# Reasoning stage: template products and mixing weight prepared inside the memory read, block-only coupling products, maximum and shift read from PSUM

## The diff under test

A class `Templates` owns the small buffers, and its steps are called from `memory_read`. Squares and norm run on VectorE after the normalised tiles. GpSimd takes the power -1/2, ahead of its `add_bias` list. Products and fold run between VectorE's first groups of four tiles. `exp`, `weigh` and `share` run once inside the memory read's main loop; sigmoid is built from exp, add and reciprocal. In `reasoning`, the 128 x 128 coupling product becomes four 32 x 32 products, one region of PSUM per group of four tiles, and the maximum and the subtraction read that region; the copies are gone. The fold's matmul and its copy come first in their lists.

```diff
 (memory_read)
@@ gpsimd
+            rotations.invert(pool)
             in_stages(k, (0, add_bias))
@@ scalar
-            in_stages(k, (0, parts), (3, spread_attn), (1, square), (3, exps), (4, spread_gated))
+            in_stages(k, (0, parts), (3, spread_attn), (1, square), (3, exps), (3, lambda t: rotations.exp(act) if t == 0 else None), (4, spread_gated))
@@ vector
-            for n in range(0, T, 4):
+            rotations.negate(dve)
+            rotations.square(dve)
+            while_waiting = (lambda: None, lambda: rotations.unit(dve), lambda: rotations.fold(dve), lambda: None)
+            for n, prepare in zip(range(0, T, 4), while_waiting):
+                prepare()
...
-            in_stages(k, (2, attend), (1, alpha), (3, shift), (5, add), (4, share))
+            in_stages(k, (2, attend), (1, alpha), (3, shift), (5, add), (4, share), (5, lambda t: rotations.weigh(dve, p_tok) if t == 0 else None),
+                      (6, lambda t: rotations.share(dve) if t == 0 else None))
 (reasoning)
@@ tensor, couple(t)
-                if t >= 2:
-                    pe.wait_ge(copied.sem, copied.after(t - 1))
-                for c in range(NC):
-                    last = pe.matmul(ps[:, 1 + t % 2, 0:P], HT[:, t % 2, c, :], HT[:, t % 2, c, :], start=(c == 0), stop=(c == NC - 1))
+                g, n = t // NT, t % NT
+                if n == 0 and g >= 2:
+                    pe.wait_ge(shifted.sem, shifted.after(g - 1))
+                for b in range(4):
+                    rows = slice(32 * b, 32 * b + 32)
+                    for c in range(NC):
+                        last = pe.matmul(ps[rows, 1 + g % 2, 32 * n:32 * n + 32], HT[:, t % 2, c, rows], HT[:, t % 2, c, rows],
+                                         start=(c == 0), stop=(c == NC - 1))
@@ tensor, order
-            pe.matmul(ps[:, 5, 0:T * 32], w["blocks"][:, :], QE...).then_inc(q_in.sem, 1)
-            turn(0)
-            pe.wait_ge(ab_ready.sem, ab_ready.after(1))
             for c in range(NC):
                 last = pe.matmul(ps[0:C, 6, c * P:(c + 1) * P], w["wet"][:, c * C:(c + 1) * C], AB[:, :], start=True, stop=True)
             last.then_inc(folded.sem, 1)
+            turn(0)
+            pe.matmul(ps[:, 5, 0:T * 32], w["blocks"][:, :], QE...).then_inc(q_in.sem, 1)
@@ scalar
-            act.activation(beta[:, :], beta[:, :], ACT.Sigmoid).then_inc(sigmoid_ready.sem, 1)
-            act.wait_ge(norm2_ready.sem, norm2_ready.after(1))
-            act.activation(nrm[:, :], nrm[:, :], ACT.Sqrt).then_inc(norm_ready.sem, 1)
-            spread_h(0)
             act.wait_ge(folded.sem, folded.after(1))
             act.copy(ENC[0:C, :, K:3 * K], ps[0:C, 6, 0:2 * P]).then_inc(z_ready.sem, 1)
+            spread_h(0)
@@ vector
-            def templates():
...
-            def diagonal(t):
-                dve.wait_ge(coupled.sem, coupled.after(t + 1))
-                for b in range(4):
-                    rows = slice(32 * b, 32 * b + 32)
-                    last = dve.tensor_copy(CP[rows, t, :], ps[rows, 1 + t % 2, rows])
-                last.then_inc(copied.sem, 1)
             def shift(g):
                 cp, x = CP[:, of(g), :], top[:, of(g)]
-                dve.wait_ge(copied.sem, copied.after(NT * g + NT))
-                link(dve.tensor_reduce(x, cp, AX.X, ALU.max))
-                dve.tensor_tensor(cp, cp, x.unsqueeze(2).broadcast_to([P, NT, 32]), ALU.subtract).then_inc(shifted.sem, 1)
+                c = ps[:, 1 + g % 2, 0:NT * 32].rearrange("p (t m) -> p t m", m=32)
+                dve.wait_ge(coupled.sem, coupled.after(NT * g + NT))
+                link(dve.tensor_reduce(x, c, AX.X, ALU.max))
+                dve.tensor_tensor(cp, c, x.unsqueeze(2).broadcast_to([P, NT, 32]), ALU.subtract).then_inc(shifted.sem, 1)
...
-            link(dve.tensor_scalar(q_tok...)); dve.tensor_tensor(QE...)
-            templates()
-            dve.wait_ge(sigmoid_ready.sem, sigmoid_ready.after(1))
-            link(dve.tensor_scalar(beta[:, :], beta[:, :], -1.0, None, ALU.mult))
-            in_stages(k, (1, diagonal), (1, group(shift)), (3, group(change_of_p)), (4, group(features)), (11, pair(add)))
+            in_stages(k, (1, group(shift)), (3, group(change_of_p)), (4, group(features)), (11, pair(add)))
```

More of the change, by code:

```diff
@@ L2466, in complex_memory @@
         p_tok = sb("p_tok", [P, k.T])
-        with ExitStack() as inner:
-            memory_read(k, inner, H1, p_tok, fold, roots)
         H2 = sb("h2", [P, k.T, D])
-        with ExitStack() as inner:
-            reasoning(k, inner, H1, H2, p_tok)
+        with ExitStack() as prepared:
+            rotations = Templates(k, prepared)
+            with ExitStack() as inner:
+                memory_read(k, inner, H1, p_tok, fold, roots, rotations)
+            with ExitStack() as inner:
+                reasoning(k, inner, H1, H2, p_tok, rotations)
@@ L2472, in complex_memory, with __init__, negate, share @@
         with ExitStack() as inner:
             routed_experts(k, inner, H2, ahead)
-def memory_read(k, mem, H1, p_tok, fold, roots):
+class Templates:
+    def __init__(self, k, mem):
+        self.k = k
+        sb = lambda name, shape: mem.enter_context(k.nc.sbuf_tensor(f"a2_{name}", shape, F32))
+        self.sq, self.norm, self.prod, self.g = sb("pc_sq", [32, 4, 32]), sb("pc_norm", [32, 2]), sb("pc_prod", [32, 4, 32]), sb("g", [32, 4])
+        self.A4, self.AB = sb("a4", [32, 4, 2, 32]), sb("ab", [64, P])
+        self.q_tok, self.QE = sb("q_tok", [P, T]), sb("q_eye", [P, T, 32])
+        self.squared, self.inverted = k.landing("pc_squared"), k.landing("pc_inverted")
+        self.negated, self.exped = k.landing("beta_negated"), k.landing("beta_exped")
+    def negate(self, dve):
+        beta = self.k.w["a2"]["beta"]
+        dve.tensor_scalar(beta[:, :], beta[:, :], -1.0, None, ALU.mult).then_inc(self.negated.sem, 1)
+    def exp(self, act):
+        beta = self.k.w["a2"]["beta"]
+        act.wait_ge(self.negated.sem, self.negated.after(1))
+        act.activation(beta[:, :], beta[:, :], ACT.Exp).then_inc(self.exped.sem, 1)
+    def share(self, dve):
+        link, beta = (lambda ins: self.k.dve(dve, ins)), self.k.w["a2"]["beta"]
+        dve.wait_ge(self.exped.sem, self.exped.after(1))
+        link(dve.tensor_scalar(beta[:, :], beta[:, :], 1.0, None, ALU.add))
+        link(dve.reciprocal(beta[:, :], beta[:, :]))
+        link(dve.tensor_scalar(beta[:, :], beta[:, :], -1.0, None, ALU.mult))
+    def square(self, dve):
+        PC = self.k.w["a2"]["pc"]
+        self.k.dve(dve, dve.tensor_tensor(self.sq[:, :, :], PC[:, :, :], PC[:, :, :], ALU.mult))
+        dve.tensor_reduce(self.norm[:, :], self.sq[:, :, :].rearrange("p (x a) d -> p x (a d)", x=2), AX.X, ALU.add).then_inc(self.squared.sem, 1)
+    def invert(self, pool):
+        n = self.norm[:, :]
+        pool.wait_ge(self.squared.sem, self.squared.after(1))
+        pool.tensor_scalar(n, n, 1e-24, None, ALU.max).then_inc(self.inverted.sem, 1)
+        pool.wait_ge(self.inverted.sem, self.inverted.after(1))
+        pool.tensor_tensor(n, n, self.k.half[0:32, 0:2], ALU.pow).then_inc(self.inverted.sem, 1)
+    def unit(self, dve):
+        link, PC, prod, g_ = (lambda ins: self.k.dve(dve, ins)), self.k.w["a2"]["pc"], self.prod, self.g
+        dve.wait_ge(self.inverted.sem, self.inverted.after(2))
+        both = PC[:, :, :].rearrange("p (x a) d -> p x (a d)", x=2)
+        link(dve.tensor_tensor(both, both, self.norm[:, :].unsqueeze(2).broadcast_to([32, 2, 64]), ALU.mult))
+        Pr, Pi, Cr, Ci = (PC[:, n, :] for n in range(4))
+        for n, (a, b) in enumerate(((Pr, Cr), (Pi, Ci), (Pr, Ci), (Pi, Cr))):
+            last = dve.tensor_tensor(prod[:, n, :], a, b, ALU.mult)
+        link(last)
+        link(dve.tensor_reduce(g_[:, :], prod[:, :, :], AX.X, ALU.add))
+        link(dve.tensor_tensor(g_[:, 0:1], g_[:, 0:1], g_[:, 1:2], ALU.add))
+        link(dve.tensor_tensor(g_[:, 1:2], g_[:, 2:3], g_[:, 3:4], ALU.subtract))
+    def fold(self, dve):
+        link, PC, prod, A4 = (lambda ins: self.k.dve(dve, ins)), self.k.w["a2"]["pc"], self.prod, self.A4
+        Pr, Pi, Cr, Ci = (PC[:, n, :] for n in range(4))
+        g_re, g_im = self.g[:, 0:1], self.g[:, 1:2]
+        X, Y = A4[:, 0, 0, :], A4[:, 0, 1, :]
+        dve.tensor_scalar(prod[:, 0, :], Pi, g_im, None, ALU.mult)
+        dve.tensor_copy(A4[:, 2, 0, :], Cr)
+        dve.tensor_copy(A4[:, 2, 1, :], Ci)
+        dve.tensor_copy(A4[:, 3, 0, :], Ci)
+        dve.tensor_scalar(A4[:, 3, 1, :], Cr, -1.0, None, ALU.mult)
+        link(dve.tensor_scalar(prod[:, 1, :], Pr, g_im, None, ALU.mult))
+        dve.scalar_tensor_tensor(X, Pr, g_re, prod[:, 0, :], ALU.mult, ALU.subtract)
+        link(dve.scalar_tensor_tensor(Y, Pi, g_re, prod[:, 1, :], ALU.mult, ALU.add))
+        dve.tensor_copy(A4[:, 1, 0, :], Y)
+        link(dve.tensor_scalar(A4[:, 1, 1, :], X, -1.0, None, ALU.mult))
+        for half in range(2):
```

(48 more changed lines are left out.)

## The program it belongs to

```python
p_tok = p.mean(axis=1)
h1 = h + attn_out                                   # end of the memory read
coupling = softmax(einsum('bnD,bmD->bnm', h1, h1) * D ** -0.5)   # per sequence of 32
neigh = einsum('bnm,bm->bn', coupling, 1.0 - p_tok)
p_new = clip(p_tok * (1.0 - sigmoid(beta) * neigh), 0.0, 0.95)
qr, qi = normalize(h1 @ enc_r_w.T, h1 @ enc_i_w.T)
Pr, Pi = normalize(P_real, P_imag); Cr, Ci = normalize(C_real, C_imag)   # 32 templates
a_re = qr @ Pr.T + qi @ Pi.T;  a_im = qr @ Pi.T - qi @ Pr.T
b_re = qr @ Cr.T + qi @ Ci.T;  b_im = qr @ Ci.T - qi @ Cr.T
g_re = (Pr * Cr + Pi * Ci).sum(-1);  g_im = (Pr * Ci - Pi * Cr).sum(-1)
t_re = a_re * g_re - a_im * g_im;  t_im = a_re * g_im + a_im * g_re
feats = concatenate([t_re * b_re + t_im * b_im, t_im * b_re - t_re * b_im], -1)
h2 = h1 + (1.0 - p_new)[..., None] * (feats @ r_out_w.T + r_out_b)
```

## Baseline

| | us |
|---|---|
| median of 3 runs (1142.9 to 1146.93) | 1144.84 |
| the profiled execution: its time | 1148.04 |
| its span, slowest core (others from 1133.9) | 1146.0 |
| PE / PEld busy | 881.9 / 731.2 |
| DVE busy | 703.5 |
| ACT / POOL busy | 411.0 / 289.0 |
| mean granted TensorE clock, slowest core | 0.859 |

### Profiler output for the unedited kernel

How to read it: one execution, slowest core, us unless ns; L and a number is a source line. 1 busy time by engine, 2 the same in 40 slices (tenths; PEclk the granted TensorE clock), 3 DMA queues, 4 the chain that set the end, 5 groups by cost and what they waited for, 6 DMA issues and landing times. The chain is left out here.

```text
span 1146.0 us, 26933 instructions; the slowest of 8 cores (1133.9 to 1146.0 us)
## 1 busy us (share of the span) xinstructions
PE 881.9 (77%) x10932; PEld 731.2 (64%) x10932; DVE 703.5 (61%) x1955; ACT 411.0 (36%) x966; POOL 289.0 (25%) x314
## 2 busy tenths in 40 slices
PE   6477977509999787887887889967587999955548
PEld 2245767409999365666765679947465888934437
DVE  3657875522333486855898579966648963137763
ACT  2336872103222054662321555533146433230012
POOL 1243342150000684544011433322301320000000
PEclk9779998658999888988997799988688998975559
DMA  8251001422000237000000000000010005000000
GB/s 223 82 169 57 3 3 33 149 100 92 21 20 21 57 99 267 3 2 1 1 2 1 1 3 3 3 1 1 11 60 1 1 2 206 1 1 4 5 0 7
DMA packets 24079, 49.15 MB, mean 43 GB/s; under 512 B 7553, under 2 KB 19062, under 8 KB 23030
## 3 DMA queue, kind: packets, MB, share of 16 engines
q1 hardware_dynamic: 22422, 44.30, 12.0%
q0 software_dynamic: 1536, 3.15, 0.9%
HBM read 40.36 MB, written 7.08 MB: 41 GB/s over the span
## 5 line engine op out<-in xcount | busy, mean ns | idle before, releaser
L611 PE MATMUL psum<-f_xt_slot,f_slot_w 128*128 128x128 f32 x552 | 67.2, 280 | 0.0
L611 PEld LDWEIGHTS psum<-f_xt_slot,f_slot_w 128*128 128x128 f32 x552 | 65.2, 196 | 0.5 <-ACT f_xt_slot L642 0.5
L677 DVE TENSOR_TENSOR f_y<-psum,f0b_w 128x192 f32<-128x192 f32 x23 | 8.2, 358 | 68.0 <-PE psum L623 68.0
L623 PE MATMUL psum<-f_slot_w,f_hidden 128*128 128x192 f32 x276 | 48.5, 326 | 0.0
L1252 POOL DMA_INDIRECT taken_rows<-routed_y,token_row x16 | 16.2, 1012 | 125.7 <-POOLq L571 122.7
L1303 PE MATMUL psum<-a_w,a_xt 128*128 128x384 f32 (+1 forms) x128 | 42.6, 485 | 3.7 <-issue 2.8
L623 PEld LDWEIGHTS psum<-f_slot_w,f_hidden 128*128 128x128 f32 x276 | 44.4, 190 | 0.0
L356 PE MATMUL psum<-f_xt,f_w 128*128 128x256 f32 x168 | 43.2, 408 | 1.1 <-PEq L3010 0.6
L857 DVE BATCH_NORM_STATS2 bn_stats<-residual 128x6 f32<-128x192 f32 x100 | 35.9, 360 | 8.4 <-POOL residual L1259 2.9
L1593 PE MATMUL psum<-f_xt,f_wqk 128*128 128x128 f32 (+1 forms) x256 | 37.6, 298 | 3.9 <-DVE f_probs_blocks L1716 3.9
L664 DVE COPY f_slot_w<-f0a_w 128x1536 f32 x23 | 21.9, 955 | 28.5 <-PE psum L611 27.8
(11 more groups left out here) (532 smaller groups left out, 2504.5 us busy)
## 6 DMA issues: line engine op xcount, KB each, us to landing
f0a_w<-in_f0a_w SPq DMA_DIRECT2D x1, 6144.0 KB, 21.6
f0b_w<-in_f0b_w SPq DMA_DIRECT2D x1, 5376.0 KB, 18.1
f_w<-in_f_w SPq DMA_DIRECT2D x1, 4096.0 KB, 16.0
tok_x<-in_tok_x SPq DMA_DIRECT2D x4, 896.0 KB, 13.7
routed_x<-tok_zeros SPq DMA_DIRECT2D x1, 2208.0 KB, 20.1
routed_y<-f_y SPq DMA_DIRECT2D x23, 96.0 KB, 1.6
a_xt<-in_f2late_w SPq DMA_DIRECT2D x1, 1920.0 KB, 7.2
a_w<-in_a_w SPq DMA_DIRECT2D x3, 576.0 KB, 4.4
```

Source lines behind the costliest of these rows:

```text
L611: last = pe.matmul(ps[:, 2 + 2 * (s % 2) + f // HALF, f % HALF * P:(f % HALF + 1) * P], w1s[:, s % RING, c, f * P:(f + 1) * P], XT[:, s % ...
L623: last = pe.matmul(ps[:, 6 + s % 2, 0:D], hid[:, s % 2, f * P:(f + 1) * P], w2s[:, s % RING, f, :], start=(f == 0), stop=(f == NF - 1))
```

## Expected

Reasoning was taken as bound by a serial prologue, then VectorE. Prologue and group 0 (9 us) plus copies (8 us and small gaps) gave about 17, less 1.5 for the memory read: 1144.8 - 15.5 = 1129.3 us, range 1125 to 1134.5.

## Measured

Run time went down by 1.1%.

Measured again in one session, the kernel before took 1146.93 us (median of 5, 1142.9 to 1148.87) and the changed one 1135.36 us (median of 5, 1131.33 to 1136.52). The ratio is 0.9894, with a 95% interval of 0.9873 to 0.9914: 1.06% faster, about 12.2 us (9.9 to 14.6). The forecast was 1129.3 us, with a range of 1125 to 1134.5; the median lies 0.9 us above it. Now and then an execution of these kernels falls into a slower state at a lower TensorE clock; every median and ratio here is of the others.

What follows compares the result with a forecast made beforehand.

Steps and rivals of the forecast that it cites:

- VectorE's copies: In reasoning from 787.28 to 819.44 us, VectorE drops 40 copies out of PSUM at 0.20 us each: 8 us and small gaps.
- The prologue and group 0: Start of reasoning: first coupling product 5 to 6 us earlier, group 0's exponentials sooner without copies and table load; 9 us together.
- The tail: Behind the last features in reasoning: 8 to 9 us stay, since its matmuls and adds are unchanged.
- The memory read: VectorE takes on work there: template steps fit SiLU waits, mixing weight and beta's share enter a busy loop; costs 1.5 us.
- GpSimd's late bias adds: In the memory read, GpSimd's bias adds start later but end before they are needed; no cost put down.
- The other side: Late bias adds delay the main loop, smaller products leave TensorE at low clock; eats 17 us, near 1149; slower 0.02.

## Afterwards

### Why the prediction had the stage right and the time wrong

The main cause of the gain is that reasoning got 17.4 us shorter (60.97 to 43.54 us, median over the cores, from the last add before it to its own last add), and two parts made it. Preparing the templates and the mixing weight early is worth 10.2 us: with VectorE's copies and the wide products put back, and only the preparation kept, the stage took 50.78 us. Not copying the coupling blocks out of PSUM, with the wait for the copies that TensorE has at each tile, is worth the other 7.2. Part of it was given back: the memory read, where the prepared work went, got 3.8 us longer. Net of both, the region is 13.6 us shorter and the whole kernel 12.2 (9.9 to 14.6).

**The prologue and group 0, put at 9 us.** Right in size, 10.0 us, but partly by luck, as one of its reasons was false. The gap to the first coupling product fell from 9.32 to 2.79 us, 6.5 us where 5 to 6 were forecast. Another 3.5 us came between that product and group 0's sum. 1.28 of them are the table load, which is gone as foreseen. The forecast gave the rest to the copies of group 0's tiles, and they were worth nothing here: with wide products and copies put back, this way took 8.45 us, against 8.54 without them. What filled their place are the first two tile intervals, 2.56 and 1.92 us before on the profiled core and 1.35 each after: 1.8 us, and 1.1 to 2.4 on the other cores. With the same wide products at full clock they were 1.32 each. That part was not in the forecast: TensorE waited through the old prologue and had a granted clock of 0.62 over 767 to 776 us (between its levels of 1.2 and 2.4 GHz), and in the changed kernel, where it waits only 0.86 us between the memory read's last products and the fold, it has 1.00 there (2.4 GHz).

**VectorE's copies, put at 8 us and small gaps.** Right: 32.01 to 24.41 us, 7.6. That maximum and subtraction from PSUM cost no more than from SBUF also held: 0.29 us each, before and after, but for group 0's subtraction, which took 0.78 us before and 0.29 after. The copies are the cause, and TensorE's smaller products are none. With one wide product in place of the four small ones and VectorE's work untouched (a kernel that leaves out the blocks' layout, so its coupling values are not the reference's) the stage took 43.12 us, not more than 43.54. Running both products took 49.40, so TensorE's time does count in this stage; but the four small ones, 16 short instructions, make a tile 1.35 us where the wide one makes it 1.32. Their worth is the layout, which puts a group's blocks where two VectorE instructions can read them.

**The tail, put at 8 to 9 us as before.** It is 7.80 us in both kernels.

**The memory read, put at 1.5 us. This is the step that failed.** It measured 3.8 us (1.93 and 1.92 in its two parts). The mixing weight and beta's share were sized right: moved out of the main loop they gave back 1.5 of the loop's 1.92 us (105.56 to 104.02); the other 0.4 was not traced. The miss is in the first part, where the prediction said that the template steps fit into waits and that GpSimd's late bias adds end before they are needed. Both are true, and it still cost 1.93 us. GpSimd's power step stood ahead of the bias adds and waited for VectorE's sums, so the adds piled up and then ran 11 to 14 in a row. VectorE's first product, which reads two operands from SBUF as the adds do, took 3.27 to 4.52 us instead of 0.69 on six of eight cores. The forecast asked when the adds would be done and put at nothing what they do to VectorE while they run. With the power step moved behind the sixth add, nothing else changed, it took 0.69 us on all eight and the part fell from 27.21 to 25.43 us, against 25.28 before.

The Trainium skill has a rule for this on its page "SBUF — State Buffer", section "Who interferes with whom": "A DVE instruction with two SBUF inputs contends with a GpSimd instruction that reads SBUF". The trace agrees in kind: the sums (one input) stay at 0.69 us beside the same adds, and the product (two) grows. Small template steps beside the adds grew too, on core 1 a product of 32x128 to 1.05 us from 0.28 and one copy of 32x32 to 0.46 from 0.17. By the same page, section "SBUF: two separate sides", whichever of the two "starts first gets the pair for the whole instruction; the other fully blocks". The trace differs from that in length: on the six cores 5 to 8 further adds, most of them of 0.58 us, started before the product ended, so it did not go on when the add that it met was over. On the other two it ran in 0.69 us and the next add took 1.03 instead of 0.58.

On four of the eight cores the delay then grew through the clock. On core 1 the sigmoid came 1.2 us late and TensorE stood 2.3 us in front of its second projection. It then ran at a granted clock of 0.60, with 3.27 us for a projection that takes 2.05 at full clock. On cores where this happened the way from sigmoid to first overlap square is 6.42 us, on the others 4.91, and in the kernel before 5.05. A longer wait was not always dearer: core 5, with the product at 4.52 us, waited 2.95 us there and kept a clock of 1.00, and its first part took 26.53 us, not the 27.89 of core 1.

**The time.** Of the 6.1 us between 1129.3 and 1135.36, 2.1 are the starting point: the forecast took 15.5 us off a median of 1144.84, and in the later session the same kernel gave 1146.93. 2.3 are the memory read's cost above 1.5. Reasoning gave 0.4 more than put down. The remaining 2 or so lie within the interval of the measurement (9.9 to 14.6 us). So the gain of 12.2 us lies within what the range allowed from 1144.84 (10.3 to 19.8), and the time lies above the range because the starting point moved as well. The program behind the changed region showed +0.7 us between the two profiles, and no cause for it was looked for.

The other side, a slowdown to about 1149 us by late bias adds and smaller products that leave TensorE at its low clock through both stages, named the late adds, which did act, but gave them 17 us and the wrong way: the adds did not come too late for anyone, they crowded out VectorE. The low clock came for one projection on four cores, and not by the smaller products: over the first 20 us of reasoning the granted clock was 1.00.

### What to carry to other kernels

Work that an engine only has room for is not free if it waits there: a step in an in-order queue that waits for another engine lets everything behind it pile up, and the pile then competes for whatever the two share. Put such a step where its input is already there. Price a copy out of PSUM by the engine that makes it and choose the product's layout so that the consumer can read PSUM directly; fewer elements on TensorE were worth nothing here. And when a prologue is cut, count the clock too: here TensorE, with a wait of 0.86 us left, started the next stage at full speed, and that was worth about 1.8 us.

### What the runs showed of the hardware

- A VectorE product of 128x512 with both inputs in SBUF took 0.69 us by itself and 3.27 to 4.52 us on six of eight cores beside 11 or 12 GpSimd adds of 0.6 us in a row. On the two others it ran through in 0.69 us while 14 adds ran. The moment of its start goes with this, but not plainly: 0.44 us into an add it ran through, and 0.45 us into one it took 4.52 us.
- Four 32x32 products over two chunks (16 instructions) are busy 0.35 us at full clock, one 128x128 product over two chunks (4 instructions) 0.61, and yet the tile's period is 1.35 us with the former and 1.32 with the latter.
- The maximum over 128x128 took 0.29 us whether read from PSUM or from SBUF. The subtraction took 0.29 us from PSUM; from SBUF it took 0.29 us in three groups and 0.78 us in group 0, while GpSimd was multiplying.
- In the memory read on core 1 TensorE's granted clock was 0.60 in the 3.4 us behind a wait of 2.3 us, and 1.00 in the 4.3 us ahead of it. On core 5 it was 1.00 in the projection behind a wait of 2.95 us.
